# Gelu experts: which event a gather waits for, and where three spline experts' weights are loaded and stored

## What was changed

Four things change, all in `gelu_experts`:

- A gather for tile n of 6 and more waits for `h_summed` of tile n-6, the end of that tile's first layer, in place of `x_turned`.
- ScalarE's tables become `STORE = {1: 3, 7: 4}` and `LOAD = {14: 6}`.
- ScalarE loads expert 5 behind the shared experts, ahead of its first routed tile.
- SP, behind the last tile's store, loads expert 7 and then stores experts 5, 6 and 7. The order of VectorE's instructions is the same as before.

```
-        STORE = {0: 3, 4: 4, 14: 5}
-        LOAD = {0: 5, 8: 6, 24: 7}
+        STORE = {1: 3, 7: 4}
+        LOAD = {14: 6}
...
                 for n in range(SLOT_TILES):
                     fetch(n + W_BUFFERS)
                     store(n)
-                for e in range(EXPERTS - 2, EXPERTS):
+                splines.load(eng, 7)
+                for e in range(5, EXPERTS):
                     splines.store(eng, e)
...
                     if s == STEPS - 2:
                         splines.store(eng, 2)
+                splines.load(eng, 5)
...
                         if n >= X_BUFFERS:
-                            eng.wait_ge(x_turned, n - X_BUFFERS + 1)
+                            eng.wait_ge(h_summed, n - X_BUFFERS + 1)
                         eng.sem_inc(gate_sem, 1)
```

## The program it belongs to

```
x = x + _L0_conv_ref(_ln_c(x), ...)          # attention over neighbours
t = t + _L0_ffn_ref(_ln_t(t), ...)           # gelu experts: the change is here
x = x + _L1_conv_ref(_ln_c(x), ...)          # attention in windows
t = t + _L1_ffn_ref(_ln_t(t), ...)           # spline experts
```

```
hs = gelu(t @ sw1.T + sb1);  shared = hs @ sw2.T + sb2            # 2 shared experts, 128 -> 512 -> 128
probs = softmax(t @ gate_w.T + gate_b);  top_v, top_i = top_k(probs, 2)
hr = gelu(t @ rw1[e].T + rb1[e]);  oe = hr @ rw2[e].T + rb2[e]    # 8 routed experts
routed = sum over the two chosen e of top_v * oe
return shared + routed
```

## Baseline

| | us |
|---|---|
| three runs: median (lowest to highest) | 957.91 (957.15 to 958.83) |
| the profiled execution | 956.43 |
| its span, first to last instruction | 954.6 |
| routed tiles, first layer of tile 0 to last output copy | 163.75 to 284.15 |
| gather-back and adding, to the last statistics | 286.45 to 331.84 |
| next attention, first transfer on SP | 335.38 |

### Its profile

How to read it: one execution, slowest core, us unless ns; L and a number is a source line. 1 busy time by engine, 2 the same in 40 slices (tenths; PEclk the granted TensorE clock), 3 DMA queues, 4 the chain that set the end, 5 groups by cost and what they waited for, 6 DMA issues and landing times.

```text
span 954.6 us, 21773 instructions
## 1 busy us (share of the span) xinstructions
PE 786.6 (82%) x7434; PEld 737.1 (77%) x7434; DVE 610.8 (64%) x1256; ACT 559.3 (59%) x1339; POOL 299.0 (31%) x320
## 2 busy tenths in 40 slices
PE   4987999586670069744999999999999999999992
PEld 3765777576670048544999999999999999999992
DVE  3889988251222328755477777777777777777752
ACT  4863432364450059423588887777777777777750
POOL 1660032363317528601113223223233322322111
PEclk9996999797795559855899999999999999999997
DMA  9603863986757100035234635306363633420100
GB/s 349 253 3 125 336 268 141 394 330 230 272 172 291 39 15 3 3 94 225 91 128 153 246 111 205 110 11 209 110 209 110 209 110 110 150 67 11 10 7 5
DMA packets 48416, 141.06 MB, mean 148 GB/s; under 512 B 5882, under 2 KB 28804, under 8 KB 43236
## 3 DMA queue, kind: packets, MB, share of 16 engines
q1 hardware_dynamic: 36388, 107.32, 30.7%
q10 hardware_dynamic: 2832, 23.20, 6.1%
q0 software_dynamic: 9136, 9.77, 5.4%
HBM read 106.65 MB, written 33.62 MB: 147 GB/s over the span
## 4 chain that ended last, share of the span: by engine, by line
PE 51%; DVE 3%; ACT 1%; DMA 1%; issue 1%; POOL 0%; DVEq 0%; POOLq 0%; ACTq 0%
PE kan_ps_h L1530 31%; PE kan_ps_y L1544 16%; PE kan_ps_slots L1211 1%; PE kan_ps_slots L1219 1%; DMA kan_slot_x<-normed_dram,slots 1%; PE kan_ps_lists L1197 1%; PE kan_ps_x L1518 0%; PE kan_ps_h L1193 0%; DMA out<-kan_y_sb,kan_slots_y 0%; ACT kan_xt L1577 0%; DVE kan_hf L1679 0%; DVE kan_hfar L1675 0%; DVE kan_hnear L1676 0%; DVE kan_hf L1683 0%; ACT kan_hnear L1591 0%
## 5 line engine op out<-in xcount | busy, mean ns | idle before, releaser
L1530 PE MATMUL kan_ps_h<-kan_xf,kan_w 128*128 128x128 f32 x2496 | 305.5, 276 | 0.0
L1530 PEld LDWEIGHTS kan_ps_h<-kan_xf,kan_w 128*128 128x128 f32 x2496 | 292.5, 193 | 0.0
L1544 PE MATMUL kan_ps_y<-kan_w,kan_hf 128*128 128x128 f32 x1248 | 153.9, 277 | 8.3 <-DVE kan_hf L1683 8.3
L1544 PEld LDWEIGHTS kan_ps_y<-kan_w,kan_hf 128*128 128x128 f32 x1248 | 147.2, 194 | 8.8 <-issue 8.8
L1760 POOL DMA_INDIRECT out<-kan_y_sb,kan_slots_y x39 | 63.8, 1636 | 235.4 <-ACT kan_y_sb L1628 235.4
L1675 DVE TENSOR_TENSOR kan_hfar<-kan_ht,kan_hfar 128x1024 f32<-128x1024 f32 x39 | 47.9, 1229 | 84.4 <-ACT kan_hnear L1591 84.4
L945 POOL DMA_INDIRECT f_slot_x<-normed_dram,f_tokens x39 | 57.3, 1468 | 141.0 <-DVE f_rows L1061 66.2
L540 DVE TENSOR_TENSOR sw_raw<-sw_raw,sw_scal 128x4096 f32<-128x4096 f32 x8 | 35.4, 4420 | 67.9 <-DMA sw_scal<-in_scalers 67.9
L915 ACT ACTIVATE f_slot_h<-f_ps_up,f_wr 128x128 f32<-128x128 f32 x156 | 44.7, 372 | 53.1 <-PE f_ps_up L843 45.0
L1577 ACT ACTIVATE kan_ht<-kan_hu,kan_biases 128x256 f32<-128x256 f32 x156 | 66.2, 496 | 13.5 <-DVE kan_hu L1702 13.5
L843 PE MATMUL f_ps_up<-f_slot_xT,f_wr 128*128 128x128 f32 x312 | 47.7, 302 | 24.4 <-DMA f_wr<-in_experts 23.7
(11 more groups left out here) (243 smaller groups left out, 1600.2 us busy)
## 6 DMA issues: line engine op xcount, KB each, us to landing
kan_w<-w_dram SPq DMA_DIRECT2D x16, 2048.0 KB
kan_w<-w_dram SPq DMA_DIRECT2D x16, 1024.0 KB, 5.3
f_wr<-in_experts SPq DMA_DIRECT2D x20, 514.0 KB
sw_raw<-in_experts SPq DMA_DIRECT2D x5, 2048.0 KB
w_dram<-sw_raw SPq DMA_DIRECT2D x4, 2048.0 KB, 6.4
w_dram<-sw_raw ACTq DMA_DIRECT2D x4, 2048.0 KB, 7.5
sw_raw<-in_experts ACTq DMA_DIRECT2D x3, 2048.0 KB
sw_raw<-in_experts SPq DMA_DIRECT2D x5, 1024.0 KB
```

The source lines that it names most:

```text
L1530: mm = eng.matmul(ps_h[n % 2][:, m, :], w12[n % 2][:, at:at + P], rhs, start=(c == 0), stop=(c == BASES))
L1544: mm = eng.matmul(ps_y[n % 2][:, :], lhs, w3[n % 2][:, i * P:(i + 1) * P], start=(i == 0), stop=(i == CH1 * FEAT - 1))
```

## A guess before measuring

Transfers were taken to set the pace in the routed tiles, and GpSimd's gathers behind the loop. Terms of -13.2 us in the loop and +5.0 behind it gave -8.2, from 957.91 to 949.7 us; range 943 to 955.

## Timing with the edit

New time over old: 0.9861, so faster.

| | us |
|---|---|
| kernel after, four runs: median (lowest to highest) | 946.14 (945.25 to 948.25) |
| kernel before, four runs beside them | 957.93 (957.15 to 958.83) |
| ratio, 95% interval | 0.9861 (0.9827 to 0.9896) |
| the profiled execution of after, and its span | 945.25, 943.4 |

The two profiled spans differ by 11.2 us (954.6 and 943.4). Of all runs told of here the ratios leave out one, 958.10 us among the seven of a2_after, which lay over 1.5% above the fastest of its kernel.

A forecast was written before the change was run, and what follows sets the result against it.

The forecast's parts named there:

- Load 5 ahead of the loop: Ahead of the routed tiles: loading expert 5 in ScalarE's idle time there changes nothing itself, 0 us.
- Tile 4: Routed loop: tile 4's weight fetch, with only store 3 beside it, lets the tile start 4.1 us earlier.
- no gain: One end of the tile 4 term: its fetch takes 13.8 us again, so nothing is gained.
- rival B: Early tiles gain nothing, one store holding tile 4's fetch and output stores as long: -1.6 us, 956.3; chance 0.10.
- Tiles 5 to 16: Routed loop: load 6 leaves this stretch, so ScalarE's output-buffer wait beside it goes, 2.45 us less, ends 0 and 4.0.
- Tile 17: Routed loop: load 6 stands ahead of its fetch where store 5 stood, 0.8 us more, ends 0 and 3.
- Tiles 26 to 30: Routed loop: load 7 gone, four fetching tiles take 10.41 us, not 17.85; 7.4 us less, ends 6.9 and 7.9.
- The gathers' wait: Routed loop: a gather's lead falls from six tiles to four, still enough; 0 us, ends 0 and +5.
- Rival A: Routed loop: later gathers set the pace and cost 18 us over 33 gathers, 968 in all; chance 0.08.
- Tail: Behind the loop: VectorE's preparation 7 holds GpSimd's gather-backs, 5.0 us more, ends 0 and 9.0.
- rivals C and D: Behind the loop: C, tail free, -13.2 us, 944.7, chance 0.10; D, tail costs 9 us, -4.2, 953.7, chance 0.12.
- The sum for the loop: Routed loop: the terms -4.1, -2.45, +0.8 and -7.4 together, -13.2 us.

The follow-up runs named there:

- a2_after: The kernel after unchanged, run again on another chip: 949.12 us, ratio 0.9873 to the kernel before.
- e1: The kernel after with the gathers' old wait (x_turned) put back: 951.80 us, ratio 0.9913 to the kernel before.
- e1b: The kernel after with the gathers' old wait (x_turned), repeated beside the kernel after on one chip: 951.32 us, ratio 0.9916 to the kernel before.
- e4: The kernel after with load 7 put back behind tile 24, stores 5 to 7 staying at the end: 954.90 us, ratio 0.993 to the kernel before.
- e3: The kernel after without VectorE's preparation of expert 7, its load and the stores staying: 944.44 us, ratio 0.9823 to the kernel before.
- e5_store3_ahead: The kernel after with store 3 moved from behind tile 1 to ahead of the routed tiles: 944.06 us, ratio 0.9817 to the kernel before.
- e2_gather_only: The kernel before with only the gathers' wait changed, to h_summed: 958.42 us, ratio 0.9974 to the kernel before.
- e8_all: The kernel after with store 3 ahead of the loop, store 4 behind tile 5, load 6 behind tile 9, load 7 behind tile 21: 939.40 us, ratio 0.9795.
- e9_load7_tile18: As e8_all, but with load 7 behind tile 18 in place of tile 21: 944.26 us, ratio 0.9801 to the kernel before.

## Looking back

### Why the prediction came out as it did

The direction and the range were right, and so were the places that it named, but not every size; the forecast was 3.6 us too small. By its terms:

- **Load 5 ahead of the loop, 0:** right. The issues cost ScalarE nothing; from the end of its idle time to tile 0 it is 0.68 us, 0.67 before. Its timeline, first of the three issues, and then the first copy of a turned tile:

```profile
152.99 0.35 ACTq L520 DMA_DIRECT2D sw_raw<-in_experts  x1
...
165.06 0.28 ACT L908 ACTIVATE f_slot_xT<-f_ps_t 128x128 f32<-128x128 f32 x1 [11.36 <-PE f_ps_t L834]
```

- **Tile 4, -4.1:** -3.9 in the profile of after, -4.3 in a2, e1, e1b and e4 (18.8 to 14.5), -3.8 in e3. The bound "no gain" falls, and rival B with it for this tile. The fetch took 10.6 us where 9.7 stood in the sum, and its issue 0.6 us sooner after tile 0, which the sum did not have, made up most of that. e5_store3_ahead shows that the one store beside it holds the fetch, as the prediction had it.
- **Tiles 5 to 16, -2.45:** the term that failed when several profiles are read. Its place was right: the stop beside load 6 has left these tiles. ScalarE had waited for an output buffer for 2.74 us beside store 4 and 3.64 and 0.27 us beside load 6 (the 6.7 of the earlier trace rows); now it waits once, beside store 4, for 3.06 us, and its other wait lies beside tile 17's fetch:

```profile
200.00 0.28 ACT L927 ACTIVATE f_slot_y<-f_ps_dn 128x128 f32<-128x128 f32 x1 [3.06 <-DMA routed_dram<-f_slot_y]
...
214.75 0.28 ACT L927 ACTIVATE f_slot_y<-f_ps_dn 128x128 f32<-128x128 f32 x1 [4.22 <-DMA routed_dram<-f_slot_y]
```

  The size was not: the profile of after has -2.5 (29.9 to 27.4), but five others with the same tables in this stretch (a2, e1, e1b, e3, e4) have 29.2 to 30.8, on average no gain against the one profile of before. What the sum had left unchanged changed: the wait beside store 4 is 3.2 to 5.1 us in those five, and TensorE ran slower. Tiles 4 to 16 as windows (columns as in the earlier trace rows), in before and then in a2_after:

```profile
182.54:212.49 29.95, 25.75 (x205) 24.75 (x206) 13.12 (x6) 16.57 (x67) 16.43 (x11) 0.93 0.89 346
```

```profile
179.87:209.12 29.25, 27.54 (x204) 27.07 (x205) 1.05 (x2) 16.61 (x67) 10.41 (x12) 0.85 0.53 188
```

  The granted clock is 0.93 in before, 0.91 in after and 0.85 to 0.87 in the five, and TensorE is busy for 25.75, 25.72 and 27.0 to 27.5 us with the same tiles. Why the clock is lower in the five stays open. In size, rival B was nearly right for these tiles.
- **Tile 17, +0.8:** -0.1; between -0.7 and +1.0 in those runs. Load 6 holds this fetch about as long as store 5 had (8.9 and 9.7 us).
- **Tiles 26 to 30, -7.4:** mis-sized by the yardstick. From the start of tile 26 to that of tile 30 it is 9.1 us in the profile of after (17.85 in the earlier trace rows), so -8.75, and -7.9 to -8.1 in a2, e1, e1b and e3. The undisturbed tiles 33 to 36 contain waits of 0.39, 0.57, 0.58 and 0.23 us for the fetches of tiles 34 to 37.
- **The gathers' wait, 0:** right in the loop (0.2 us of waiting). Rival A falls. Over the whole program it may be worth 2 to 5 us, which was not told apart from nothing and for which the forecast had no room: its ends were 0 and a cost.
- **Tail, +5.0:** +4.5 in this pair, +4.6 to +5.0 in a2, e1 and e1b. The price read from the loop's preparation, 3.05 + 0.95 + 0.95, came back in the rows as 4.04, 1.90 and 1.90. e3_no_prep7 shows the mechanism, so rivals C and D fall. The Trainium skill ("SBUF — State Buffer", section "SBUF: two separate sides") states the port pair's lock with a condition that the prediction left out: an operation of VectorE with two inputs in SBUF takes the pair only against a GpSimd operation that reads SBUF. The trace agrees with a lock, each held gather ending 0.8 us after VectorE's operation; that a gather meets the condition by the row numbers it reads from SBUF no run here shows.

The sum for the loop was -13.2. The profile of after has -16.2; a2, e1, e1b and e3 have -12.8, -11.2, -13.3 and -13.3. The mean of the five is -13.4, nearly the predicted sum; that is in part luck, since one term in it gave less and one more. The profile of after is the quickest of the five, and its own loop alone would have been too kind a reading. What stays open is the rest of the 3.6 us: the second chip gave 11.9 us (960.46 less 948.59) where the first gave 11.8, so it is no accident of one chip. Two candidates were not settled. One is the gathers' wait; the kernel with the old one lies twice where I had forecast the whole change (0.9913 and 0.9916, forecast 949.7 / 957.9 = 0.9914). The other is the baseline: before was profiled once, and its loop of 116.6 us may be a short one. The 118.9 of e2_gather_only does not settle that, since 2.0 of the 2.3 us between them lie in tiles 4 to 16, where it waits 4.3 us for gathered rows.

### To carry to other kernels

In a loop that fetches small pieces, moving a large transfer from tile to tile may move its cost and not remove it, because a fetch, an output store or a gather meets it (here load 7 cost 5.5 to 9 us behind each of the tiles 18, 21 and 24); look for the stretch in which nothing waits for a transfer (here the end of the shared experts) and try it there before shuffling tables. A transfer that is moved to a tail brings its follow-up work with it: price what that work does to the engine that the tail hangs on. Before a term of 2 us is believed, look at the same stretch in several profiles of the same code.

### What the hardware showed

- A fetch of 0.5 MB that takes 3.7 us alone took 9.5 us (226.12 to 235.58 in e8_all) and 11.5 us (213.30 to 224.76 in e9_load7_tile18) behind a 3.4 MB load on the other queue, even when that load had been issued 4.7 us earlier. In e8_all it is held nearly until the load is through (VectorE's first multiply of that load begins at 236.51); I had expected a few microseconds between to be enough.
- A store of 3 MB held one 64 KB output store so long that ScalarE idled 5.25 us before the next copy (e5_store3_ahead, ScalarE's timeline). In the same kernel one gather-back took 5.16 us, more than VectorE's 4.4 us operation itself: it began 0.1 us behind that operation and ended 0.8 us after it.

  The copy and all gather-backs of that kernel:

```profile
193.85 0.28 ACT L928 ACTIVATE f_slot_y<-f_ps_dn 128x128 f32<-128x128 f32 x1 [5.25 <-DMA routed_dram<-f_slot_y]
```

```profile
L954 POOL DMA_INDIRECT f_wr<-routed_dram,f_rows x32: 940/944/5162, 267.3 to 312.4; - x32
```

- The same code differs by 3.4 us in the loop between two executions (after and a2_after, on two chips): 1.9 at tiles 4 to 16, where a store lies beside output stores, and 1.3 at tiles 24 to 30.
